# Experts of one batch merged with the capped attention of the next, PSUM shared four banks to four

**Profile.** The page is one execution under the profiler, slowest core; times in us unless marked ns, Lnnn a source line. Parts: engine busy times, 40 slices in busy tenths (PEclk is TensorE's granted clock), DMA queues, the critical chain, the costliest instruction groups (busy, mean ns, idle before and its releaser), DMA issues. The chain is left out here.

```text
span 4327.7 us, 81773 instructions
## 1 busy us (share of the span) xinstructions
PE 3471.5 (80%) x31570; PEld 2558.9 (59%) x31634; DVE 2254.1 (52%) x5239; ACT 2005.5 (46%) x2970; POOL 881.9 (20%) x1370
## 2 busy tenths in 40 slices
PE   0678979699668788969957788897995788797998
PEld 0455756477556565646845566564684557565677
DVE  5436558553434556754343545866434364585633
ACT  1684236343286334634239523563424943265342
POOL 2410112202330202120333010212033202121113
PEclk9898989799899898979979879897997989898899
DMA  6000000102200000010300000000030000001012
GB/s 256 8 1 30 6 1 2 42 2 98 67 1 1 30 6 1 1 42 11 124 32 1 30 1 6 2 12 32 23 122 21 1 30 6 1 2 42 1 62 93
DMA packets 47079, 134.97 MB, mean 31 GB/s; under 512 B 7142, under 2 KB 8552, under 8 KB 42888
## 3 DMA queue, kind: packets, MB, share of 16 engines
q1 hardware_dynamic: 46728, 130.24, 8.6%
HBM read 112.79 MB, written 17.43 MB: 30 GB/s over the span
## 5 line engine op out<-in xcount | busy, mean ns | idle before, releaser
L705 DVE TENSOR_REDUCE a_MX<-a_S 128x1 f32<-128x512 f32 (+3 forms) x1152 | 603.3, 553 | 146.7 <-PE a_S L526 86.0
L649 ACT ACTIVATE a_P<-a_S 128x1024 f32<-128x1024 f32 (+1 forms) x480 | 449.2, 938 | 443.6 <-PE a_O L560 214.9
L560 PE MATMUL a_O<-a_P,a_Vh 128*32 128x128 f32 (+1 forms) x11520 | 522.5, 281 | 137.9 <-ACT a_P L649 137.7
L496 PE MATMUL a_S<-a_QT,a_KT 99*128 99x128 bf16 (+6 forms) x3264 | 592.3, 281 | 0.6
L560 PEld LDWEIGHTS a_O<-a_P,a_Vh 128*32 128x32 f32 (+1 forms) x11520 | 348.3, 115 | 236.9 <-ACT a_P L649 173.1
L522 PE MATMUL a_S<-a_KT,a_QT 96*128 96x512 bf16 (+3 forms) x1152 | 406.3, 363 | 38.2 <-DVE a_MX L705 20.9
L496 PEld LDWEIGHTS a_S<-a_QT,a_KT 99*128 99x128 bf16 (+2 forms) x3328 | 280.7, 99 | 149.1 <-issue 64.0
L1951 POOL TENSOR_TENSOR h_hl<-h_g,h_hh 128x512 fp32r<-128x512 f32 (+1 forms) x136 | 176.6, 1299 | 751.7 <-ACT h_hh L1911 750.8
L638 ACT ACTIVATE a_T<-a_S 128x1536 f32<-128x1536 f32 x192 | 278.4, 1451 | 61.4 <-PE a_S L496 39.9
L649 ACT ACTIVATE a_P<-a_T 128x1536 f32<-128x1536 f32 x192 | 282.8, 1475 | 0.0
L502 PE MATMUL a_S<-negkb,ident 128*128 128x128 bf16 x1280 | 250.4, 223 | 15.0 <-issue 10.0
(11 more groups left out here) (368 smaller groups left out, 8273.9 us busy)
## 6 DMA issues: line engine op xcount, KB each, us to landing
h_shares<-gates SPq DMA_DIRECT2D x64, 256.0 KB, 4.4
f3uph<-cut_wup_h SPq DMA_DIRECT2D x16, 768.0 KB, 5.0
f3upl<-cut_wup_l SPq DMA_DIRECT2D x16, 768.0 KB, 6.5
f3dnh<-cut_wdn_h SPq DMA_DIRECT2D x20, 384.0 KB, 3.6
f3dnl<-cut_wdn_l SPq DMA_DIRECT2D x20, 384.0 KB, 4.6
h_shares<-gates SPq DMA_DIRECT2D x48, 96.0 KB, 2.6
X<-in_x SPq DMA_DIRECT2D x4, 1024.0 KB, 5.7
s_w1g_raw<-in_w1g SPq DMA_DIRECT2D x4, 1024.0 KB, 5.0
```

The source lines that it names most:

```text
L496: last = nc.tensor.matmul(dst, KT[0:r, u if kper else 0, j, kb * P:(kb + 1) * P], QT[0:r, u, j, qb * P:(qb + w) * P], start=first, stop=en ...
L560: last = nc.tensor.matmul(O[gr * GW:(gr + 1) * GW, sl * P:(sl + 1) * P], v, p, start=(s == 0 and r == 0), stop=True, skip_group_check=True)
L649: nc.scalar.activation(Pb[(u * NS + s) % NPB][:, 0:w], src[:, 0:w], ACT.Exp, scale=50.0 if cap else scale).then_inc(exp_done, 1)
L705: nc.vector.tensor_reduce(MX[:, qb, (a // 4):(a // 4) + 1], S1[(u * NC + ci) % 2][:, 0:(e - a) * P], AX.X, ALU.max).then_inc(mx_taken, 1)
```

**Timings so far.**

| what | value |
|---|---|
| median time of three runs | 4332.46 us (4331.91 to 4333.99) |
| profiled execution, its own time | 4329.37 us |
| its span | 4327.7 us, granted TensorE clock 0.902 |
| busy over the span | TensorE 80%, VectorE 52%, ScalarE 46%, GpSimd 20% |
| setup, first batch | 0 to 107 us |
| projection, rotation, capped attention, first batch | 107 to 292 us: 185 us |
| of it the attention's core | 147 to 292 us |
| experts, last batch | 4158 to 4327.7 us: 169.7 us |
| of it the stretch without routing and closing | 4184 to 4309 us |

**Task.**

```
# first mixer (16 heads of 16, 4 key/value heads)
q, k, v = x @ Wq.T, x @ Wk.T, x @ Wv.T
q, k = rope(rmsnorm(q)), rope(rmsnorm(k))
s = 50 * tanh(q @ k.T * 0.25 / 50)          # causal, masked
x = layernorm(x + softmax(s) @ v @ Wo.T + bo)
...
# last feed-forward part: a shared expert and 8 routed ones, the best 2 of them per token
shared = (silu(x @ sg.T) * (x @ su.T)) @ sd.T * sigmoid(x @ gate.T)
for e in range(8):
    w_e = weight of expert e for the token, or 0
    combined += w_e * ((silu(x @ g[e].T) * (x @ u[e].T)) @ w2[e].T)
x = layernorm(x + shared + combined)
```

**Patch.** Projection, norm with rotation and capped attention become programs that yield a number ahead of each piece, and so do the experts. A merging function hands each engine the pieces of both programs in the order of these numbers, so that all engines see one common order. In a loop over the first three batches, the experts of a batch and the front part (projection to attention) of the next batch run in one block. The front of the first batch runs alone after the setup, and the experts of the last batch run alone. Each side has four PSUM banks: attention's segments are 512 columns wide (9 per head), with two score banks; the experts have one gate bank, one up bank and two for sums, which VectorE adds into the residual after each group. The high parts of the experts are made by VectorE. A key head is turned once for its four query heads, before once for each query head. Because both sides' tiles must fit in SBUF, the split weights of three stages are kept in DRAM by the setup and loaded ahead of their stages.

```diff
...
+SEG0 = 4
...
+def blend(*programs):
+    ahead = []
+    for i, p in enumerate(programs):
+        s = next(p, None)
+        if s is not None:
+            ahead.append([s, i, p])
+    while ahead:
+        turn = min(ahead, key=lambda x: (x[0], x[1]))
+        yield turn[0]
+        s = next(turn[2], None)
+        if s is None:
+            ahead.remove(turn)
+        else:
+            turn[0] = max(turn[0], s)
...
+class CappedAttention:
+    D, NH, K0, ROWS, GW, NG, NSL, NPB = 16, 16, 256, 96, 32, 4, 2, 3
...
+        self.SEG = segments(SEG0, self.NG, self.place)
+        self.NS = len(self.SEG)
...
+        self.Pb = [sb(f"P{i}", [P, SEG0 * P]) for i in range(self.NPB)]
+        self.Tb = [sb(f"T{i}", [P, SEG0 * P]) for i in range(2)]
+        self.Sp = banks[0:2]
+        self.TP = banks[2][:, :].bitcast(BF16)
+        self.TO = banks[2][:, 0:self.NSL * P]
+        self.O = banks[3]
...
+        def scores(n, s):
+            g = n * NS + s
+            if s == 0:
+                pe.wait_ge(self.untangled, self.turns.index(("q", n)) + 1)
+                if n == 0:
+                    pe.wait_ge(self.zeroed, 2)
+            if g >= 2:
+                pe.wait_ge(self.tanh_done, g - 1)
...
+        def weigh(n, s):
+            g = n * NS + s
+            pe.wait_ge(self.exp_done, g + 1)
...
+        for n in range(NH + 1):
+            after = self.split(n + 1) if n + 1 < NH else []
+            for s in range(NS):
+                yield self.seg(n, s)
+                if n < NH:
+                    scores(n, s)
+                if s == 1 and len(after) == 2:
+                    turn(*after[0])
+                if s == 3 and after:
+                    turn(*after[-1])
+                if s >= 2 and n < NH:
+                    weigh(n, s - 2)
+                if s < 2 and n:
+                    weigh(n - 1, NS - 2 + s)
+                if s == 5 and n:
...
+    def scalar(self, act):
+        nc = self.nc
+        total = self.NH * self.NS
+        for g in range(total + 1):
+            yield self.when(g)
+            if g < total:
+                act.wait_ge(self.s_ready, g + 1)
+                if g >= 2:
+                    act.wait_ge(self.exp_done, g - 1)
+                nc.scalar.activation(self.Tb[g % 2][:, :], self.Sp[g % 2][:, 0:SEG0 * P], ACT.Tanh,
+                                     scale=0.25 / 50.0).then_inc(self.tanh_done, 1)
+            if g:
+                h = g - 1
+                act.wait_ge(self.tanh_done, h + 1)
+                if h >= self.NPB:
+                    act.wait_ge(self.pv_done, h - self.NPB + 1)
+                nc.scalar.activation(self.Pb[h % self.NPB][:, :], self.Tb[h % 2][:, :], ACT.Exp,
+                                     scale=50.0).then_inc(self.exp_done, 1)
...
+class Front:
+    def __init__(self, nc, c, core, name, raw, low, raw_loaded, W, Y, consts, e50, rope, pace):
+        sb = lambda n, shape, dt=F32: c.enter_context(sbuf(nc, f"{name}_{n}", shape, dt))
+        banks = [c.enter_context(psum(nc, f"{name}_bank{i}", [P, CH], F32)) for i in range(4)]
...
+            self.project = Project(nc, early, core, name + "_p", raw, low, raw_loaded, W, QK, V, SQ, banks,
+                                   lambda t: pace(t * 1.5))
+            ps = banks[3][:, 0:8].rearrange("p (h s) -> p h s", h=4)
+            self.norm = NormRope(nc, early, core, name + "_r", self.project.moved, QK, SQ, RT, V, SV, SVT, e50, *rope,
+                                 ps, lambda i: pace((6.0, 11.5, 14.5, 20.0, 26.0)[i]))
+        self.attention = CappedAttention(nc, c, core, name + "_a", self.norm, QK, V, SVT, Y, consts, banks,
+                                         lambda g: pace(30.0 + 1.5 * g))
...
+    def scalar(self, act):
+        yield from blend(self.project.scalar(act), self.norm.scalar(act), self.attention.scalar(act))
...
+        with ExitStack() as c, Core(nc) as core:
+            raw, low = raw_and_low(nc, c, "first_xt", [P, KC, T])
+            xt_sent = core.sem("first_xt_sent")
+            front = Front(nc, c, core, "first", raw, low, (xt_sent, 16), (WH["w0qkv"], W["w0qkv"]), Y, front_consts,
+                          e50, ROPE[0], lambda s: s)
+            with nc.Block() as block:
+                @block.sync
+                def _(sp):
+                    sp.dma_start(raw[:, :, :], dram["xt"][:, :, 0:T]).then_inc(xt_sent, 16)
+                    for h in range(NCH):
+                        at = slice(h * NT // NCH, (h + 1) * NT // NCH)
+                        sp.dma_start(X[:, at, :], dram["x"][:, at, :]).then_inc(x_loaded[h], 16)
...
+        with nc.Fori(0, B - 1) as b, Core(nc) as whole:
+            batch(nc, whole, b, True, x_loaded, dram, out, W, WH, X, (XTH, XTL), Y, ident, negq, negk, ones, BIAS,
+                  diag, NA, e50, eps, ROPE, scratch)
+        with Core(nc) as whole:
+            batch(nc, whole, B - 1, False, x_loaded, dram, out, W, WH, X, (XTH, XTL), Y, ident, negq, negk, ones,
+                  BIAS, diag, NA, e50, eps, ROPE, scratch)
...
+            sp.wait_ge(wa_cut, 1)
+            sp.dma_start(scratch["wa_h"], f32(wah[:, :, :])).then_inc(kept, 16)
+            sp.dma_start(scratch["wa_l"], f32(wal[:, :, :])).then_inc(kept, 16)
...
+            act.wait_ge(loaded, all_loaded)
+            nc.scalar.activation(NA[:, :], W["alog"][:, :], ACT.Exp).then_inc(al, 1)
+            act.wait_ge(red, 2)
+            nc.scalar.activation(SC[:, 0:2, :], SC[:, 0:2, :], ACT.Sqrt).then_inc(rooted, 1)
...
+            if more:
+                source = dram["x"][:, NT:B * NT, :]
+                next_x = (source[:, bass.ds(b * NT, NT), :], x_loaded)
+                moe = Experts(nc, c, core, "h3", ring, X, XT, identf, both("wr"), W["idx"][:, :], eps,
+                              scratch["gates"], given, next_x, stamps((0.0, 0.0), (0.2, 40.0), (1.0, 246.0),
+                                                                       (1.2, 300.0)))
+                ahead = Front(nc, c, core, "next", raw, low, (xt_sent, 16), both("w0qkv"), Y0,
+                              (ident, identf, negk), e50, ROPE[0], lambda s: s)
+                with nc.Block() as block:
+                    @block.sync
+                    def _(sp):
+                        weave(moe.sync(sp))
+                    @block.tensor
+                    def _(pe):
+                        weave(moe.tensor(pe), ahead.tensor(pe))
...
+                    def _(act):
+                        weave(moe.scalar(act), ahead.scalar(act))
...
+        self.order = []
+        for k in range(len(self.steps)):
+            for n in range(self.upto[k - 1] if k else 0, self.upto[k]):
+                self.order += [("g", n), ("u", n)]
+            if k:
+                self.order += [("d", k - 1, i) for i in range(self.HT)]
+        self.order += [("d", len(self.steps) - 1, i) for i in range(self.HT)]
+        self.place = {x: i for i, x in enumerate(self.order)}
...
+        self.pg, self.pu, self.acc = pb("pg"), pb("pu"), [pb(f"acc{i}") for i in range(2)]
...
+        def hidden(n, side):
+            k, j, kind, i, u, a, e = self.flat[n]
+            p, h = self.steps[k]
+            if side == 0:
+                if j == 0 and h == 0:
+                    pe.wait_ge(ring.up_loaded[p % 2], 32 * (p // 2 + 1))
+                if n:
+                    pe.wait_ge(self.up_done if self.small(n - 1) else self.gate_done, n)
+            elif self.small(n):
+                return
+            elif n:
+                pe.wait_ge(self.up_done, n)
...
+            if i == 0:
+                pe.wait_ge(self.split, upto[k])
+                if h == 0:
+                    pe.wait_ge(ring.down_loaded[p % 2], 32 * (p // 2 + 1))
+                if k == 0:
+                    pe.wait_ge(self.gates_out, NCH)
+            if k and i % 2 == 0:
+                pe.wait_ge(self.added, self.HT * (k - 1) + i + 2)
...
+        for n in range(len(self.flat)):
+            yield self.when(self.place[("u", n)])
...
+            act.wait_ge(self.gate_made, n + 1)
+            if n == 1:
+                act.wait_ge(self.routed, 1)
+            if n >= self.SLOTS:
+                act.wait_ge(self.split, n - self.SLOTS + 1)
+            r = self.rows(n)
+            nc.scalar.activation(G[n % self.SLOTS][0:r, :], self.pg[0:r, :], ACT.Silu).then_inc(self.gate_done, 1)
...
+        def high(n):
+            k, j = self.flat[n][:2]
+            dve.wait_ge(self.up_done, n + 1)
+            if k >= 2 and j == 0:
+                dve.wait_ge(self.made, 2 * (k - 1))
+            r = self.rows(n)
+            high_part(nc, self.H[0][k % 2][0:r, j, :], self.G[n % self.SLOTS][0:r, :]).then_inc(self.high_done, 1)
...
+        def add(k, b):
+            p, h = self.steps[k]
+            dve.wait_ge(self.made, 2 * k + b + 1)
+            if k >= NCH:
+                dve.wait_ge(self.added, self.HT * (k - 1))
...
```

(199 more changed lines are left out.)

1074 lines of the change are left out of this document (671 added, 403 removed).

**Forecast.** ScalarE was to bound each merged stage, at 332 us; three merges save 69 us, less 25 (first front), 12 (setup) and 3 (last experts), a net gain of about 29 us: 4303 us, between 4225 and 4375.

**Outcome.** The edit cost 4.1% of the run time.

The changed kernel takes 4507.31 us (median of four runs, 4505.66 to 4514.42), the kernel before 4332.18 us in the same runs: a ratio of 1.0408, with a 95% interval of 1.039 to 1.0426. It is 175 us slower. The profiled execution's span went from 4327.7 to 4507.0 us.

The account below looks back on a forecast made before the run.

Parts of the forecast that it names:

- The merged stage at 332 us: Experts merged with the next batch's front: 332 us likeliest against about 355 apart, saving 23 us each, together 69.
- ScalarE's work as 292 us: In a merged stage: attention pairs 171 us, Silus with table loads 86, projection, square roots, routing and the rest some 35.
- 23 for filling and closing: Start and end of a merged stage, in which ScalarE idles: they make its 292 us into 315.
- 17 for scores that come late: Merged stage: ScalarE sometimes waits for scores, only two banks lying between expert products; 315 us becomes 332.
- TensorE at some 262 us, fitting beneath: Merged stage: TensorE's work of some 262 us was to fit beneath ScalarE's path.
- Table loads and Silus among the segments at 86 us: Merged stage: about 27 of 34 Silus fall between attention segments, each 3.2 us with two table loads: 86 us.
- A pair of 512-wide activations, tanh and exponential, at 1.19 us, 171 for 144: Attention in the merged stage: 144 narrow pairs take 171 us where ScalarE's part took 140.
- The first front at +25 us: First batch's projection to attention, running alone with short segments and its own load: about 25 us more.
- Setup at +12 us: Setup keeps more weights in DRAM and starts cutting later: 12 us more.
- the last experts at +3: Last batch's experts, running alone with half the banks: 3 us more.
- The slower side: Merged stages: two-bank round trip and table loads do not overlap, 350 us each, 4357 us; slower by over 0.2%: chance 0.33.

**Why the prediction was wrong.**

The prediction said 4303 us, a gain of 29 us; the kernel takes 4507 us, 175 more than before. The mechanisms it named were the right ones; its sum for the merged stage was not.

- **The main cause.** A merged stage takes 402 us where the two stages before took 359 in turn. PSUM shared four to four makes attention's activations narrow, and the merging that was to pay for that is eaten by two things: ScalarE switches its function table 55 times among the segments of a stage, and the common order makes TensorE and ScalarE wait for each other. With the sharing alone, the stages one after the other, the kernel took 4471.9 us: 139 us lost. With tanh in place of Silu, so that no switch is needed for the experts' gates (their outputs are then other ones), the changed kernel took 4340.9 us instead of 4507.3; with the product with V put one segment later, and all the switches, 4388.0 us; with both, 4282.7 us, under the 4333.2 us of the kernel before.
- **The merged stage at 332 us: the step that failed.** The prediction counted ScalarE's work as 292 us, and it is 282.6 (26.6 before the first attention segment, 250.5 among the segments, 5.5 in the closing). But it allowed only 40 us of idle ScalarE: 23 for filling and closing, 17 for scores that come late. Measured are 119, nearly all in three parts: 36.4 before the first segment, since routing, projection and rotation take 63 us; 9.5 in the closing; and 72.5 among the segments, nearly all before a tanh that waits for scores. The prediction treated the common order as a small friction on a limit set by ScalarE's sum. With two score banks, and a product with V only two segments behind, it is a loop through both engines: TensorE waits for the exponential, then has an expert's product to do, then makes the scores that ScalarE waits for. Moving the product with V one segment back took the same work of ScalarE from 323 to 284 us.
- **TensorE at some 262 us, fitting beneath.** Too low: it was busy 316 us in the merged stage, at a granted clock of 0.90, and still 290 us, at 0.95, with tanh in place of Silu and the later product with V. In the first front, the score products (384 instead of 256) and the products with V (in groups of 8 instead of 24) are busy 126.8 us where they were 85.9. The lines are TensorE's groups in the first front before and after (tiles, count; busy us, mean ns; idle us before them and what ended it):

```profile
L496 PE MATMUL a_S<-a_QT,a_KT 128*128 128x128 bf16 (+3 forms) x256 | 43.2, 282 | 0.0
L560 PE MATMUL a_O<-a_P,a_Vh 128*32 128x128 f32 x1152 | 42.7, 283 | 34.4 <-ACT a_P L649 34.4
```

```profile
L1197 PE MATMUL first_bank<-first_a_QT,first_a_KT 128*128 128x128 bf16 (+3 forms) x384 | 64.0, 256 | 1.0 <-DVE first_a_QT L1067 0.8 <-ACT first_a_T L1265 0.3
L1218 PE MATMUL first_bank<-first_a_P,first_a_Vh 128*32 128x128 f32 x1152 | 62.8, 291 | 44.6 <-ACT first_a_P L1272 42.3
```

  In the changed kernel TensorE waits, and this is not what sets its time; with both edits TensorE is busy 242.5 of 250 us among the segments, and it is.
- **Table loads and Silus among the segments at 86 us.** About right: 70.5 us of loads and 16 of Silus. The prediction took Silu's table to be another than tanh's too, which it is not (see the end); but an exponential follows behind each such tanh, so the count of two loads stays. The Trainium skill, "ScalarE: Activation LUTs", section "Table sets: the hidden batching unit", says to batch activations by table set; merging two programs with different sets on ScalarE does the opposite. The trace agrees with the load of 1283 ns that the same page of the Trainium skill gives in its section "What ACT_TABLE_LOAD costs", but not with a drain of 1.38 us beside it: between the tanh that ends at 1227.87 us and the exponential that starts at 1229.18 us lie 1.31 us.
- **A pair of 512-wide activations, tanh and exponential, at 1.19 us, 171 for 144.** Right: their mean times are 596 and 624 ns, and in the first front a pair comes every 1.21 us in the median. From the first tanh to the end of the last exponential it takes 175 us, against 141 before.
- **The first front at +25 us.** It took 36 more: 34 from the first tanh to the last exponential, and the first tanh comes 44 us after the front's start, 41 before.
- **Setup at +12 us, the last experts at +3.** Wrong in sign, small in size: the first front starts at 102 instead of 107 us (with a load of its own, so that its first product comes at 108.5 instead of 105.8 us), and from the routing's first copy to the end the experts take 163.0 instead of 166.8 us.
- **The slower side.** The prediction's strongest way to a slower kernel was this one, the round trip and the loads not overlapping, but at 350 us a stage and 4357 us in all. The mechanism was right; the stage was 402 us. Over the 292 us that the prediction counted as ScalarE's work, 350 us leave 58 us of idle time, half of the 119 measured.

**What to carry to other kernels.**

Before two stages are merged because their busy engines differ, add up what the engine they share must do extra (here 55 table loads of 1.28 us a stage, and narrower instructions because memory is shared), and then follow one turn of the merged order by hand: if each engine's next instruction waits for the other's last, the times add and do not overlap, whatever the shares of busy time say. Look at how far behind its producer each consumer stands in the order: one segment more of lag, for one more buffer, was worth 119 us here. Look at the other engine's sum too: once the waits were gone, TensorE's 242.5 us of work in 250 were the limit. And run the two halves apart with the shared resources first: that showed that the sharing, with all that came with it, had cost 139 us before any overlap was won.

**What the hardware showed.**

TensorE's clock fell where TensorE waited more. In the changed kernel the clock granted among the segments was 0.94, with tanh in place of Silu 0.99, with the later product with V 0.98, and the same products were busy 264.4, 246.1 and 248.6 us. How much of what either edit won is clock was not separated. Lines of TensorE's timeline in the changed kernel show one such fall:

```profile
1220.94 0.43 PE L1218 MATMUL next_bank<-next_a_P,next_a_Vh 128*32 128x128 f32 x8 [2.17 <-ACT next_a_P L1272]
...
1222.39 0.63 PE L2518 MATMUL h_pg<-XTh,f3uph 128*128 128x512 f32 x1
1222.81 0.63 PE L2518 MATMUL h_pg<-XTl,f3uph 128*128 128x512 f32 x1
...
1225.70 0.39 PE L2518 MATMUL h_pu<-XTh,f3upl 128*128 128x512 f32 x1
1225.93 0.39 PE L2518 MATMUL h_pu<-XTh,f3uph 128*128 128x512 f32 x1
```
